# Tails of queries and keys taken two parts at a time across two PSUM banks, with the expert counting moved ahead of the queries

**Profiler page.** The page is one execution under the profiler, slowest core; times in us unless marked ns, Lnnn a source line. Parts: engine busy times, 40 slices in busy tenths (PEclk is TensorE's granted clock), DMA queues, the critical chain, the costliest instruction groups (busy, mean ns, idle before and its releaser), DMA issues.

```text
span 2335.8 us, 58638 instructions
## 1 busy us (share of the span) xinstructions
PE 2082.9 (89%) x18574; PEld 1989.9 (85%) x18574; DVE 1546.4 (66%) x5133; ACT 1189.8 (51%) x3994; POOL 1144.6 (49%) x2150
## 2 busy tenths in 40 slices
PE   3578999999999999999999999999995789999997
PEld 3568999889899998989999899999995788888887
DVE  3445677777767777776777777767774566766663
ACT  3335555555555555555555555555552444444443
POOL 0122445445444544554454455445444376677767
PEclk9769999999999999999999999999997899999999
DMA  9476544454454445444444544444451333333322
GB/s 213 87 215 168 130 109 107 109 124 114 113 126 115 107 109 125 110 112 127 119 107 109 123 113 111 123 123 104 109 125 42 65 69 69 66 63 70 70 44 24
DMA packets 306781, 249.27 MB, mean 107 GB/s; under 512 B 86370, under 2 KB 299457, under 8 KB 306673
## 3 DMA queue, kind: packets, MB, share of 16 engines
q1 hardware_dynamic: 249660, 217.42, 37.2%
q0 software_dynamic: 41984, 19.26, 6.3%
q10 hardware_dynamic: 15093, 12.03, 1.9%
HBM read 121.53 MB, written 108.18 MB: 98 GB/s over the span
## 4 chain that ended last, share of the span: by engine, by line
issue 32%; PE 25%; POOL 18%; DVE 14%; ACT 6%; DMA 3%; POOLq 1%; ACTq 1%; SPq 0%; DVEq 0%
PE bank L1576 22%; POOL slot_rows L773 8%; POOL probs L791 3%; ACT probs L979 2%; DVE neg_max L1317 2%; DVE v_out L1231 1%; DVE zs L1498 1%; DVE o_l L1334 1%; DMA bias_raw<-in_L_attn_b_qkv 1%; DVE o_l L1335 1%; PE bank L1876 1%; POOL rs L717 1%; DVE z_row L1245 1%; PE bank L1741 1%; DVE zs L1497 1%
## 5 line engine op out<-in xcount | busy, mean ns | idle before, releaser
L791 POOL TENSOR_TENSOR probs<-probs,row_inv 83x330 f32<-83x330 f32 x256 | 187.5, 732 | 367.8 <-DVE row_inv L1321 363.2
L979 ACT ACTIVATE probs<-bank,neg_max 83x165 f32<-83x165 f32 x512 | 197.4, 390 | 273.0 <-DVE neg_max L1317 272.8
L1576 PE MATMUL bank<-pt_h,v_h 83*128 83x168 f32 (+1 forms) x1024 | 275.6, 271 | 0.0
L1576 PE MATMUL bank<-pt_l,v_h 83*128 83x168 f32 (+1 forms) x1024 | 265.1, 261 | 0.0
L1576 PE MATMUL bank<-pt_h,v_l 83*128 83x168 f32 (+1 forms) x1024 | 263.8, 261 | 0.0
L773 POOL DMA_INDIRECT slot_rows<-z_row,slot_i x128 | 220.3, 1721 | 40.3 <-issue 37.3
L872 POOL DMA_INDIRECT out_rows<-y_out,token_i x128 | 205.9, 1608 | 47.3 <-issue 39.2
L1576 PE MATMUL bank<-xt_l,wq_hb 128*128 128x166 f32 x768 | 212.6, 277 | 0.0
L1576 PE MATMUL bank<-xt_h,wq_h 128*128 128x166 f32 x768 | 211.0, 275 | 1.6 <-DVE o_l L1335 1.6
L1576 PE MATMUL bank<-xt_l,wq_h 128*128 128x166 f32 x768 | 211.1, 275 | 0.0
L1576 PE MATMUL bank<-xt_h,wq_l 128*128 128x166 f32 x768 | 210.8, 274 | 0.0
(11 more groups left out here) (248 smaller groups left out, 8211.1 us busy)
## 6 DMA issues: line engine op xcount, KB each, us to landing
v_rows<-v_out SPq DMA_DIRECT2D x128, 288.0 KB, 2.6
v_h<-v_rows SPq DMA_DIRECT2D x128, 288.0 KB, 3.9
v_l<-v_rows SPq DMA_DIRECT2D x128, 288.0 KB, 5.4
v_rows<-v_out SPq DMA_DIRECT2D x128, 240.0 KB, 3.0
q_h<-q_h SPq DMA_DIRECT2D x32, 330.0 KB, 3.5
slot_rows<-empty_row ACTq DMA_DIRECT2D x8, 1313.0 KB
zs_in<-slot_rows SPq DMA_DIRECT2D x32, 328.2 KB
up_raw<-in_L_ffn_w SPq DMA_DIRECT2D x8, 768.0 KB
```

The source lines that it names most:

```text
L791: nc.gpsimd.tensor_tensor(p, p, row_inv[:, g, :].unsqueeze(2).to_broadcast([T0, 2, S]), ALU.mult).then_inc(probs_ready, 1)
L979: last = nc.scalar.activation(probs[:, g % 3, t, 0:S], src[:, t, 0:S], ACT.Exp, bias=neg_max[:, g, t:t + 1], accum_out=row_sum[:, g, t:t + 1])
L1576: last = nc.tensor.matmul(dst, lhs, rhs, start=start and n == 0, stop=stop and n == len(pairs) - 1)
```

**Timings so far.**

- median of 3 runs: 2345.26 us (2339.01 to 2349.66)
- profiled execution, its own time: 2338.04 us
- its span: 2335.8 us
- TensorE matmul (PE) busy: 2082.9 us, 89%
- VectorE (DVE) busy: 1546.4 us, 66%
- ScalarE (ACT) busy: 1189.8 us, 51%
- GpSimd (POOL) busy: 1144.6 us, 49%
- granted TensorE clock, mean: 0.959 of full speed

**Task.**

```python
h = tok(x, W, b, cls_tok, pos_emb); h = concatenate([h, txt], axis=1)     # 32 x 165 x 192
qkv = layernorm(h) @ W_qkv + b_qkv                                        # W_qkv: 192 x 3*8*192
q, k, v = split(qkv, 3); each .reshape(b, HEADS, n, HIDDEN)               # 8 heads of 192
attn = softmax(einsum('bhqd,bhkd->bhqk', q, k)) / sqrt(192)
h = h + einsum('bhal,bhlv->bhav', attn, v).reshape(b, n, 8*192) @ W_proj + b_proj
logits = layernorm(h) @ gate_w.T; top_p, top_i = top_k(softmax(logits), 2)
pos = cumsum(onehot(top_i)) - 1            # place of each token in its expert's list
y = expert(...)                            # w13, silu, w2 on up to cap rows of each expert
out = h + sum over the two experts of weight * y
```

**Patch.** The 64-feature tails are regrouped by a new order of the weight and bias columns. Part 2g now holds the tails of heads 4g and 4g+2, part 2g+1 those of heads 4g+1 and 4g+3. After the odd part, one instruction reads 64 partitions of both banks and writes the tails of two neighbouring heads. Thus two neighbouring parts take, on ScalarE and on VectorE each, two instructions for the first 128 features and two for the tails, where there were two and four. The tails of both parts are taken with the odd part, and the even part's bank is released with it. The odd part's tails on ScalarE wait until VectorE has taken the even part's main block (main_low). So that a pair lies in neighbouring banks, the value product of step 10 moves between queries and keys, and the counting of the experts stands in front of all queries. To have the choice of experts ready by then, choose_most(0), choose_first(0), choose_most(1) and choose_first(1) with the weights move one place forward, from steps 8, 8, 9, 10 to 7, 8, 8, 9.

```diff
@@ class Uses, the order of the banks
-                uses += [v[s - 4]] if s >= 4 and leads else []
-            uses += q[0:1] if leads else []
-            uses += routing[2:] if follows else []
-            uses += q[1:] + k + v[7:] if leads else []
-            return uses + y[1:]
+                uses += [v[s - 4]] if 4 <= s < 10 and leads else []
+            if not leads:
+                return uses + routing[2:] + y[1:]
+            return uses + (routing[2:] if follows else []) + q + v[6:7] + k + v[7:] + y[1:]
-            "before": xt + v[:4] + q + k + v[4:],
+            "before": xt + v[:4] + q + v[4:5] + k + v[5:],
@@ pieces, the columns of the weights
-            return [(both(dst[:, :, 0:256]), src[:, :, :, 0:128]), (both(dst[:, :, 256:]), src[:, :, :, 128:D])]
+            four = lambda t: t.rearrange("p (g b) c -> p g b c", b=2)
+            tails_ = src.rearrange("p n k d -> p (n k) d").rearrange("p (g h b) d -> p g h b d", h=2, b=2)
+            return [(both(dst[:, :, 0:256]), src[:, :, :, 0:128])] + [
+                (four(dst)[:, :, b, 256:].rearrange("p g (h d) -> p g h d", h=2), tails_[:, :, :, b, 128:D]) for b in range(2)]
+        def tail_banks(part, kind, n):
+            begin = {"before": 0, "first": uses.size("before")}.get(part, uses.size("before") + uses.size("first"))
+            first = (begin + uses.lists[part].index((kind, n - 1))) % GB
+            return ring_banks[:, first:first + 2, 2 * SP:2 * SP + S].rearrange("p k s -> p s k")
@@ the bias (SP queue)
-            sp.dma_start(bias_raw[0:paired, 256:].rearrange("n (k d) -> n k d", k=2), pairs[:, :, 128:D]).then_inc(bias_loaded, 16)
+            for b in range(2):
+                ends = b_qkv[0:2 * W].rearrange("(g h b d) -> g h b d", h=2, b=2, d=D)[:, :, b, 128:D]
+                sp.dma_start(bias_raw[b:paired:2, 256:].rearrange("n (h d) -> n h d", h=2), ends).then_inc(bias_loaded, 16)
@@ ScalarE, qk_high
-                nc.scalar.copy(pairs[:, :, 2 * n:2 * n + 2], src[:, 0:2, 0:S].rearrange("p k s -> p s k"))
-                nc.scalar.copy(r[0:64, 2 * n, :], src[0:64, 2, 0:S])
-                nc.scalar.copy(r[0:64, 2 * n + 1, :], src[64:128, 2, 0:S]).then_inc(ring_act, 1)
+                last = nc.scalar.copy(by_token(main)[:, :, 2 * n:2 * n + 2], src[:, 0:S, :])
+                if n % 2:
+                    a.wait_ge(main_low, (0 if part == "before" else i * 4 + 4) + 2 * (kind == "k") + n // 2 + 1)
+                    ends = tail_banks(part, kind, n)
+                    for half in range(2):
+                        js = slice(2 * (n - 1) + 2 * half, 2 * (n - 1) + 2 * half + 2)
+                        last = nc.scalar.copy(by_token(pair)[0:64, :, js], ends[64 * half:64 * half + 64])
+                last.then_inc(ring_act, 1)
@@ VectorE, qk_low
-                nc.vector.tensor_tensor(by_token(lm), src[:, 0:2, 0:S].rearrange("p k s -> p s k"), by_token(hm).bitcast(F32), ALU.subtract)
-                for k in range(2):
-                    j = 2 * n + k
-                    dst = by_chunk(q_l1)[0:64, j, :] if kind == "q" else r[64:128, j, :]
-                    last = nc.vector.tensor_tensor(dst, src[64 * k:64 * k + 64, 2, 0:S], r[0:64, j, :].bitcast(F32), ALU.subtract)
-                last.then_inc(ring_dve, 1)
+                last = nc.vector.tensor_tensor(by_token(lm)[:, :, js], src[:, 0:S, :], by_token(hm)[:, :, js].bitcast(F32), ALU.subtract)
+                if n % 2 == 0:
+                    last.then_inc(main_low, 1)
+                else:
+                    ends = tail_banks(part, kind, n)
+                    for half in range(2):
+                        js = slice(2 * (n - 1) + 2 * half, 2 * (n - 1) + 2 * half + 2)
+                        dst = by_token(q_l1)[0:64, :, js] if kind == "q" else by_token(pair)[64:128, :, js]
+                        last = nc.vector.tensor_tensor(dst, ends[64 * half:64 * half + 64], by_token(pair)[0:64, :, js].bitcast(F32), ALU.subtract)
+                    last.then_inc(ring_dve, 2)
@@ VectorE, turn
                         if s == 7:
                             choose_likelihood(i - 1)
+                            choose_most(0)
                         if s == 8:
-                            choose_most(0)
                             choose_first(0)
+                            choose_most(1)
                         if s == 9:
-                            choose_most(1)
-                        if s == 10:
                             choose_first(1)
                             choose_weights()
...
-                if leads:
-                    qk_low(i, part, "q", 0)
                 if follows:
                     route_counts(part, i, i - 1)
                 if leads:
+                    qk_low(i, part, "q", 0)
                     qk_low(i, part, "q", 1)
-                    qk_low(i, part, "q", 2)
                 if follows:
                     route_slots(i - 1)
                 if leads:
+                    qk_low(i, part, "q", 2)
                     qk_low(i, part, "q", 3)
+                    v_low(i, part, 6)
@@ TensorE, turn
-                    if s >= 4 and leads:
+                    if 4 <= s < 10 and leads:
                         v_product(i, part, s - 4)
-                if leads:
-                    qk(i, part, "q", 0)
                 if follows:
                     counting(part, i, i - 1)
...
-                for n in range(1, 4):
+                for n in range(4):
                     qk(i, part, "q", n)
+                v_product(i, part, 6)
                 for n in range(4):
                     qk(i, part, "k", n)
                 v_product(i, part, 7)
```

More of the change, by code:

```diff
@@ L157, in sem @@
             return persistent.enter_context(nc.semaphore(name))
-        bank = [persistent.enter_context(nc.psum_tensor(f"bank{n}", [128, 512], F32)) for n in range(8)]
-        ring = bank[:GB]
+        ring_banks = persistent.enter_context(nc.psum_tensor("ring_banks", [128, GB, 512], F32))
+        ring = [ring_banks[:, n, :] for n in range(GB)]
+        bank = ring + [persistent.enter_context(nc.psum_tensor(f"bank{n}", [128, 512], F32)) for n in range(GB, 8)]
         score_bank = bank[5:7]
@@ L331, in build @@
         q_doubled = sem("q_doubled")
+        main_low = sem("main_low")
         o_doubled = [sem(f"o_doubled{t}") for t in range(2)]
@@ L445, in ring_bank @@
             return ring[(begin + uses.lists[part].index(name)) % GB]
+        def tail_banks(part, kind, n):
+            begin = {"before": 0, "first": uses.size("before")}.get(part, uses.size("before") + uses.size("first"))
+            first = (begin + uses.lists[part].index((kind, n - 1))) % GB
+            assert first + 1 < GB
+            return ring_banks[:, first:first + 2, 2 * SP:2 * SP + S].rearrange("p k s -> p s k")
         def carried(eng, row, carrier):
@@ L619, in turn @@
                 load_v(i + 1, 0)
-                store_v(part, i, 5, 6)
+                store_v(part, i, 5)
                 double_o(i, part, 1)
                 double_q(i, part)
-                store_v(part, i, 7)
+                store_v(part, i, 6, 7)
             sp.wait_ge(stage1_done, 4)
@@ L922, in _ @@
                 if r == 0:
-                    a.wait_ge(bias_loaded, 16 * 3)
+                    a.wait_ge(bias_loaded, 16 * 4)
                     nc.scalar.copy(bias_h[:], bias_raw[:]).then_inc(bias_high, 1)
@@ L942, in qk_high @@
                 src = use(part, i, (kind, n))
-                src = src[:, 0:3 * SP].rearrange("p (k s) -> p k s", k=3)
+                src = src[:, 0:2 * SP].rearrange("p (k s) -> p s k", k=2)
                 main, pair = (q_h[:, 0, :], q_h[:, 1, :]) if kind == "q" else (k_h, k_hl)
-                r = pair[:, 0:ROWS].rearrange("p (s j) -> p j s", j=HEADS)
-                pairs = main[:, 0:ROWS].rearrange("p (s j) -> p s j", j=HEADS)
-                nc.scalar.copy(pairs[:, :, 2 * n:2 * n + 2], src[:, 0:2, 0:S].rearrange("p k s -> p s k"))
-                nc.scalar.copy(r[0:64, 2 * n, :], src[0:64, 2, 0:S])
-                nc.scalar.copy(r[0:64, 2 * n + 1, :], src[64:128, 2, 0:S]).then_inc(ring_act, 1)
+                by_token = lambda t: t[:, 0:ROWS].rearrange("p (s j) -> p s j", j=HEADS)
+                last = nc.scalar.copy(by_token(main)[:, :, 2 * n:2 * n + 2], src[:, 0:S, :])
[6 more added lines that the diff above has]
+                last.then_inc(ring_act, 1)
             def xt_high(i, part, b):
@@ L1028, in turn @@
                         zt_evac(part, i, i - 1)
-                    if s >= 4 and leads:
+                    if 4 <= s < 10 and leads:
                         v_evac(i, part, i + 1, s - 4)
                 if leads:
-                    for kind in "qk":
-                        for n in range(4):
-                            qk_high(i, part, kind, n)
+                    for n in range(4):
+                        qk_high(i, part, "q", n)
+                    v_evac(i, part, i + 1, 6)
```

(31 more changed lines are left out.)

**Estimate beforehand.** TensorE was taken to bound the turns where the change acts. From 2345 us, 17 for the early choice plus 1 in stage 1 minus 3 for shorter evacuations gave 2360 us, range 2340 to 2372 us.

**After the run.** The kernel now needs 2.5% more time.

| | before | after |
|---|---|---|
| median | 2346.26 us | 2405.86 us |
| lowest to highest of 4 runs | 2339.01 to 2349.66 | 2396.16 to 2410.63 |
| profiled execution, its own time | 2338.04 us | 2410.32 us |
| its span | 2335.8 us | 2408.1 us |

The ratio is 1.0253, 95% interval 1.0209 to 1.0297. The forecast was 2360 us, 2340 to 2372 us: the direction is right, the size too small: 60 us came where 15 were forecast.

The account below looks back on a forecast made before the run.

Parts of the forecast that it names:

- the three instructions cost 0.56 us a turn, 17 us in all: VectorE, choose_most(0) ahead of the last reciprocal: three dependent instructions on the path, 0.56 us for each of 31 turns, 17 us.
- TensorE's clock as given: TensorE, turns where the change acts: it runs at the full granted clock and hardly pauses; no term for a clock change.
- the tails are off the path: ScalarE and VectorE, turns: paired tails save time off the path, since ScalarE idles before each part until TensorE fills it.
- their saving: ScalarE and VectorE tails: 330 elements as pairs should cost what 165 did, saving each engine nearly 4 us a turn.
- The wait before the first scores was forecast to stay 0.74 us: TensorE, once a turn: the chain behind the last key part stands as before, so the 0.74 us stay.
- nothing waits for what the earlier counting frees: GpSimd, turns: the earlier counting frees it earlier, at a time when nothing waits for it; no size given.
- shorter evacuations before the first turn give back 3 us and stage 1 costs 1: Before the first turn: shorter evacuations give back 3 us; in stage 1 extra weight pieces and a bias transfer add about 1.
- The rival named in the prediction: Last keys released early enough to end the wait before first scores, choice hidden: 2322 us; 0.14 for faster by over 0.5%.

**Why the prediction had the direction right and the size wrong.**

The sums over 31 turns below run from the first to the last writing of the chosen experts: 1559.2 us in the kernel before, 67.1 us more in the changed one.

**The main cause.** The change puts three VectorE instructions, the first search for the most likely expert, in front of the reciprocal for the last head. VectorE works in order, GpSimd normalises only after the reciprocal, and TensorE transposes only after GpSimd. TensorE's wait there went from 0.35 to 1.31 us a turn, and behind 15 of these waits its clock fell to half for a stretch that cost 1.5 us. Alone in the kernel before, the earlier choice of experts made it 2397.9 us instead of 2342.5; taken out of the changed kernel (those three instructions one step later), it left 2352.6 us of 2405.9. The experiments nearly add up: 56 us from the choice and 7 us from all else, against 67 us for both, over 31 turns. The two half-clock stretches that stand behind waits before the first scores came only with both together.

**That the three instructions cost 0.56 us a turn, 17 us in all: the step that failed.** The path and the instructions were the right ones, but the size was taken from other rows than the prediction says: those from 1053.52 to 1054.08 us are the same operations of the second search, where GpSimd was idle. At their new place GpSimd runs x_norm, and the two that read two SBUF tensors went from 0.17 us each to 0.45 and 0.24 us; VectorE was held for 1.05 us and TensorE for 0.96 us more. Over 31 turns the waits for probabilities grew by 28 us, from 42.0 to 70.1. With x_norm moved behind the last head, the group took 0.70 us and TensorE's wait fell to 0.95 us. The Trainium skill, page "SBUF — State Buffer", section "SBUF: two separate sides", says that a VectorE instruction with two SBUF inputs and a GpSimd instruction that reads SBUF exclude each other from a shared pair of ports. The trace agrees in part: the reduction before them, with one input, kept its 0.17 us, but an instruction with two SBUF inputs at 1094.23, under x_norm by the profile's rough GpSimd spans, kept its 0.17 us too. That x_norm lengthens the two is what moving it showed; which instructions beside GpSimd are lengthened is not settled. The lengthening stood in the trace of before, had it been looked for: the first of the two, a comparison, took 0.34 us at 1050.76, under GpSimd's normalisation, and 0.17 us at 1053.71:

```profile
1050.76 0.34 DVE L1280 TENSOR_TENSOR rt<-rt,r 83x16 f32<-83x16 f32 x1
...
1053.71 0.17 DVE L1280 TENSOR_TENSOR rt<-rt,r 83x16 f32<-83x16 f32 x1
```

**The step that was missing: the clock.** The prediction took TensorE's clock as given, because it was full throughout the turns before. After the wait of 1.31 us it fell to 1.2 GHz in about every second turn, 17 stretches in all with those behind other waits, at 1.5 us each: 26 us. Behind waits of 0.35 us (before) and of 0.95 us (x_norm moved) it never fell between 215 and 1740 us. So the longer wait was paid nearly twice. The Trainium skill, page "TensorE: Matmul & The Clock Gate", section "What's actually happening", states two levels, 1.2 and 2.4 GHz, set by how busy the array has been. The trace agrees on the two levels: the granted clock was 1.00 or 0.50 of full. The length of one wait does not settle whether it falls: with x_norm moved it stayed full behind the wait of 2.16 us before the first scores below, and in the changed kernel it stayed full behind half of the waits of 1.31 us.

```profile
1357.11 0.30 PE L1600 MATMUL bank<-k_h,q_h 128*83 128x166 f32 x1 [2.16 <-DMA q_h<-q_h]
```

What tells one wait from the next is open.

**That the tails are off the path: right, though their saving was sized too high.** VectorE's and ScalarE's busy times fell by 88 and 85 us, 2.7 us in each of 32 turns where nearly 4 were forecast, and nothing that a time shows came of it. One cause of the smaller saving is that a tail of 330 elements did not cost what one of 165 did where it was a query's: 0.61 us on average instead of 0.49. With the early search put back and paired tails still in, the kernel took 2352.6 us against 2342.5 before. A pair of key tails costs ScalarE 0.95 us for two instructions of 330 elements, as two of 165 did, and the chain behind the last key part still is three instructions on ScalarE and three on VectorE. The wait before the first scores was forecast to stay 0.74 us, and in most turns is 0.79; in the others it is longer, for the reason that follows.

**That nothing waits for what the earlier counting frees: slightly wrong.** The copy that doubles the queries now lands a median of 6.1 us after its issue instead of 3.5. With the early search put back, TensorE still waited for that copy 7 times, 9.3 us in total, and all its waits before the first scores came to 28.3 us over 31 turns against 22.4 before. These 5.9 us are most of the 7 us that are left. Why the copy lands late is open, as two things changed around it. The counting in front of the queries starts GpSimd's scatters earlier: the first is issued some 3 us before the copy, where it was 1 us. And the value product that moved between queries and keys puts a store of values 0.6 us behind the copy, where the kernel before had none in flight; in the changed kernel (x2 are two issues in one row):

```profile
1007.95 0.50 SPq L594 DMA_DIRECT2D q_h<-q_h  x1
1008.55 7.03 SPq L582 DMA_DIRECT2D v_rows<-v_out  x2
```

No run moved the scatters or the store alone.

**That shorter evacuations before the first turn give back 3 us and stage 1 costs 1: not settled, small.** No run shows either term. The first scores began at 128.97 us in the changed kernel's profile, at 123.99 us in that of the kernel with the search put back, whose code up to there is the same, and at 123.67 us before. The start varies by more than the effect.

**The rival named in the prediction**, that shorter tails would release the last keys early enough to end the wait before the first scores (2322 us), did not occur: that wait grew from 22.4 to 30.8 us over 31 turns.

The 67 us over 31 turns are thus 28 us of longer wait for the last head, 26 us of half clock, and 8 us at the first scores (30.8 against 22.4 us); some 5 us are not assigned. The kernel before with only the choice moved leaves as much: of its 56.0 us, 28.7 are the longer wait (70.7 against 42.0) and 22.5 are 15 stretches of half clock. So this rest comes with the choice too.

**What to carry to other kernels.**

Before small instructions are moved on an engine that seems to have room, look at what stands behind them in its queue: here 1.05 us in front of one reciprocal reached TensorE through GpSimd as 0.96 us. Take their duration from a place where the same neighbours are busy as at the new one, above all for VectorE instructions with two SBUF inputs beside GpSimd. And where TensorE runs at full clock with short waits, a wait that grows may cost more than its length; read the granted clock in short windows behind it, since a page in 40 slices shows 9 throughout.

**What the runs showed of the hardware that was not expected.**

- TensorE dropped to 1.2 GHz behind about half of the waits of 1.31 us, and behind none of those of 0.95 us, at the same place in the program. Yet single waits of 1.78 us (early search put back) and 2.16 us (x_norm moved), at another place, left the clock full.
- Tails of queries written in pairs are dearer than those of keys, with the same shape. ScalarE's groups of the changed kernel from 300 to 1700 us (busy us, mean ns of one, idle before):

```profile
L966 ACT CAST q_h<-ring_banks 64x330 fp32r<-64x330 f32 x108 | 65.9, 610 | 9.2 <-DVE q_l L1239 8.6
...
L966 ACT CAST k_hl<-ring_banks 64x330 fp32r<-64x330 f32 x104 | 49.4, 475 | 2.6
```

  Of the two instructions of a query pair one takes 0.74 us and so the other, by the mean of 0.61, about 0.48 us. VectorE's subtractions of the same tails show the same: 0.61 us for queries, 0.50 us for keys. The query tails lie in the second half of a tile whose halves are 1321 elements long, so their pairs start at other offsets than those of the keys. The Trainium skill, page "Advanced Engine Details and Errata", section "SBUF Cachelines", says that SBUF has lines of 16 bytes and that an access to a different line each time is penalised. By it every second pair of the query tails, which starts 12 bytes into a line if the tile itself starts on one, would touch two lines where the others touch one. That is only argued: no run changed the offset.
